# A late stage for the last 68 query columns of 16-head attention

## What was changed

The pair loop works on the first 512 query columns only: 4 query tiles, 8 reductions and 16 exponentials a pair. The last 68 columns of all 16 heads are their own stage. Their row maxima are two further "late pairs" of the first pass (16 reductions over 68 partitions, each of four pairs' two halves), of which all but two are issued within the loop. Their second pass has 8 items of 4 exponentials of 4 x 68 columns: 5 exponentials stand in the chain, 3 behind its norm, and the other 24 between the steps of the first two layer tiles. Their values, denominators, projection (with a new operand `wo_rest`), update and norm stand among steps 1 to 3 of the layers. The chain runs over 512 columns in two pieces instead of 580 in three. The gates are now made by GpSimd, and the raw x is turned early and kept by ScalarE. The value projections of tiles 2 to 4 move from the first step into steps 2 to 4, the shift products move from step 1 to step 2, and most of the warming matmuls in and behind the loop are gone.

```diff
+HALF = CH // 2
 REST = OWN - CH
+MQ = CH // P
 H, HD = 16, 8
...
-PIECES = ((0, P), (P, HALF), (HALF, OWN))
+PIECES = ((0, P), (P, CH))
+UPDATES = ((0, P), (P, HALF), (HALF, CH))
 
 EARLY = 16
 OPENING = (3, 4, 3)
-WARM = 2
-TAIL = (1, 3)
-GAPS = 3
 FIRST_GAPS = 2
-FILL = (2, 3, 4)
+FILL = 4
 DRAIN = (1, 1, 1, 1)
 
-FP = 2 * QT
+FP = 2 * MQ
+LATE_PAIRS = 2
+STEPS = FP * (PAIRS + LATE_PAIRS)
 FIRST_WARM = (2, 5, 6)
 TURN_FIRST = 2
 HEAD_START = 4
 LEAD = 6
 UK = 4
 UNITS = KT // UK
-UNIT_SLOTS = 2 * UK + 2
+UNIT_SLOTS = 2 * UK
 BY_PICK = 2
 SLOTS = UNITS * UNIT_SLOTS
...
 RING = 2
-TURNED = 2 * PARTS * QT
+TURNED = 2 * PARTS * MQ
+
+QUAD = 4
+REST_SPREAD, REST_ATTENDED, REST_CENTRED, REST_VAR = range(1, 5)
+REST_KEPT, REST_DEN_LOGGED, REST_INVERTED, REST_SQUARED, REST_LOGGED, REST_ROOTED = range(1, 7)
+REST_CONTEXT_READY, REST_UPDATED, REST_SCALED, REST_INPUT_READY = range(1, 5)
+ITEMS = UNITS * PAIRS // 2
...
-def den_pos():
-
-    return score_pos(PAIRS - 1, SLOTS - 1) + 1
+TAIL_ORDER = (("lift", 0), ("lift", 1), ("rest", 0), ("den", 0), *(("rest", i) for i in range(1, 2 * QUAD)),
+              ("turn", 0), *(("rest", i) for i in range(2 * QUAD, ITEMS * QUAD)))
+
+
...
+
+
+def unit_of(t):
+
+    p, k = divmod(t, FP)
+    if p >= PAIRS:
+        return MQ * (p - PAIRS) + k // 2, slice(CH, OWN), k % 2
+    q, half = divmod(k, 2) if p else (k % MQ, k // MQ)
+    return p, slice(q * P, (q + 1) * P), half
...
 def period_steps(p):
 
     first = FP + (LEAD + FP * p if p else HEAD_START)
-    steps = list(range(first, max(first, min(FP + LEAD + FP * (p + 1), FP * PAIRS))))
+    steps = list(range(first, FP + LEAD + FP * (p + 1)))
     shares = max(len(steps), FP)
...
             def place_rows(p):
                 sp.wait_ge(bank_read, turn_pos(p) + 1)
                 for a in range(2):
-                    sp.dma_start(q_stack[SIDE * a + SROWS:SIDE * a + HROWS, p, :],
-                                 max_rows[TURNED // 2 * a:TURNED // 2 * (a + 1), p % 2, :]
+                    to, n = q_stack[SIDE * a + SROWS:SIDE * a + HROWS], P
+                    if p < PAIRS:
+                        to = to[:, p, 0:CH]
+                    else:
+                        to, n = to[:, MQ * (p - PAIRS):MQ * (p - PAIRS + 1), CH:OWN], REST
+                    sp.dma_start(to, max_rows[TURNED // 2 * a:TURNED // 2 * (a + 1), p % 2, 0:n]
                                  ).then_inc(rows_placed[p % 2], 16)
 
...
@@ -489,7 +515,9 @@
                     sp.dma_start(dst, src, allow_slow_non_contiguous=True).then_inc(layer_loaded, 16)
                 if p:
                     pack(p - 1)
+            place_rows(PAIRS)
             pack(PAIRS - 2)
+            place_rows(PAIRS + 1)
 
...
+            def make_gates():
+
...
+                nc.gpsimd.tensor_scalar(x_t[:, :], x_t[:, :], ga_bias[:, 0:1], None, ALU.add).then_inc(x_based, 1)
 
             def make_table():
             split_max(0)
-            for p in range(PAIRS - 1):
-                split_max(p + 1)
+            split_max(1)
+            make_gates()
+            for p in range(2, PAIRS):
+                split_max(p)
             make_table()
+            for p in range(PAIRS, PAIRS + LATE_PAIRS):
+                split_max(p)
 
...
             def first_pass(t, a):
-                p, k = divmod(t, FP)
-                q, half = tile_and_half(p, k)
+                p, cols, half = unit_of(t)
                 if a:
 
                     after(pe, ring_read, t - 1)
-                    if k == 0 and p >= BY_PICK:
+                    if t % FP == 0 and BY_PICK <= t // FP < PAIRS:
                         pe.wait_ge(stacked[p], FILL_INC)
-                    elif p and t <= FP + 2:
-                        pe.wait_ge(second_kept, k + 2)
+                    elif FP <= t < FP + 2:
+                        pe.wait_ge(second_kept, t - FP + 2)
+                    elif t == FP * PAIRS:
+                        pe.wait_ge(second_kept, len(SECOND_PICKS))
+                        pe.wait_ge(first_q_kept, 2)
                 rows = head_rows(a, SROWS)
-                mm = nc.tensor.matmul(ring[t % 2][:, a, :], q_stack[rows, p, q * P:(q + 1) * P],
+                mm = nc.tensor.matmul(ring[t % 2][0:cols.stop - cols.start, a, :], q_stack[rows, p, cols],
                                       k_stack[rows, p, half * CH:(half + 1) * CH], start=True, stop=True)
                 if not a:
                     mm.then_inc(ring_filled, 1)
...
                 mm.then_inc(weighed, 1)
 
+            def rest_scores(i):
+
+                _, _, p, a, u = rest_part(i)
+                at, rows = tail_pos("rest", i), head_rows(a, HROWS)
+                pe.wait_ge(bank_read, at + 1 - BANKS)
+                if i == 0:
+                    pe.wait_ge(rows_placed[PAIRS % 2], placed(PAIRS))
+                elif i == ITEMS * QUAD // 2:
+                    pe.wait_ge(rows_placed[(PAIRS + 1) % 2], placed(PAIRS + 1))
+                for k in range(UK):
+                    kt = UK * u + k
+                    mm = nc.tensor.matmul(ps_score[at % BANKS][:, k * REST:(k + 1) * REST],
+                                          k_stack[rows, p, kt * P:(kt + 1) * P], q_stack[rows, p, CH:OWN],
+                                          start=True, stop=True)
+                mm.then_inc(bank_filled, 1)
+
+            def rest_values(j):
+
+                g, u = divmod(j, UNITS)
+                pe.wait_ge(bank_read, tail_pos("rest", QUAD * j + QUAD - 1) + 1)
+                if j == 0:
+                    pe.wait_ge(out_kept, PAIRS)
+                for k in range(UK):
+                    for c in range(QUAD):
+                        mm = nc.tensor.matmul(ps_out[32 * c:32 * c + VW, g * REST:(g + 1) * REST],
+                                              v_slots[:, UK * u + k, QUAD * g + c, :], rest_probs[:, j % 2, c, k, :],
+                                              start=(u == k == 0), stop=(u == UNITS - 1 and k == UK - 1))
+                mm.then_inc(rest_weighed, 1)
+
             def last_denominators():
-                at = den_pos()
+                at = tail_pos("den", 0)
                 pe.wait_ge(out_kept, PAIRS)
-                after(pe, bank_read, at + 1 - BANKS)
+                pe.wait_ge(bank_read, at + 1 - BANKS)
                 nc.tensor.matmul(ps_score[at % BANKS][:, 0:HALF], den_spread[:, :], head_out[:, (PAIRS - 1) % 2, :],
                                  start=True, stop=True).then_inc(bank_filled, 1)
 
-            def lift_denominators():
-
-                pe.wait_ge(raw_kept, 1)
-                pe.wait_ge(lift_loaded, 32)
+            def lift_denominators(b):
+
+                at = tail_pos("lift", b)
+                pe.wait_ge(lift_loaded, 16 * 3)
                 for i in range(2):
                     pe.wait_ge(outs_packed[i], 64 * ((PAIRS - i) // 2))
-                for b in range(2):
-                    nc.tensor.matmul(ps_lift[b][0:PACKED, 0:HALF], den_lift[:, :], packed[:, b * HALF:(b + 1) * HALF],
-                                     start=True, stop=True).then_inc(lifted, 1)
-
-            def turn_raw():
-
-                pe.wait_ge(ring_read, FP * PAIRS)
-                for k in range(QT):
-                    mm = nc.tensor.transpose(ring[1][:, k // 4, (k % 4) * P:(k % 4 + 1) * P], x_tok[:, k, :],
-                                             identity[:, :])
+                pe.wait_ge(bank_read, at + 1 - BANKS)
+                nc.tensor.matmul(ps_score[at % BANKS][0:PACKED, 0:HALF], den_lift[:, :],
+                                 packed[:, b * HALF:(b + 1) * HALF], start=True, stop=True).then_inc(bank_filled, 1)
+
+            def turn_raw(m):
+
+                for k in ((0, 1, 2, 3), (4,))[m]:
+                    mm = nc.tensor.transpose(ps_raw[m][:, (k % 4) * P:(k % 4 + 1) * P], x_tok[:, k, :], identity[:, :])
                 mm.then_inc(raw_turned, 1)
-                pe.wait_ge(wo_loaded, 16 * 4)
 
             def project_context():
 
+                pe.wait_ge(ring_read, STEPS - 1)
                 for b in range(2):
                     pe.wait_ge(packed_ready, b + 1)
                     nc.tensor.matmul(ps_attn[b][:, 0:HALF], wo_packed[:, :], packed[:, b * HALF:(b + 1) * HALF],
                                      start=True, stop=False)
...
                 steps = period_steps(p)
                 for g in range(SLOTS // 2):
-                    if 2 * g == TURN_AT and p + 1 < PAIRS:
+                    if 2 * g == TURN_AT:
                         turn_max(p + 1)
                     scores(p, 2 * g)
                     for t in steps[g]:
                         for a in (1, 0):
                             first_pass(t, a)
                     scores(p, 2 * g + 1)
-                    if not (p or g // (UK + 1)):
+                    if not (p or g // UK):
+                        pe.wait_ge(out_cleared, 1)
                         keep_warm(FIRST_GAPS, ps_out)
                     for group in value_groups(p, g):
```

(232 more changed lines are left out.)

295 lines of the change are left out of this document (165 added, 130 removed).

## The computation

```python
def local(x, wqkv, q_scale, k_scale, wo, ln_g, ln_b, w1, b1, w2, b2):   # one of 2 layers, 8 heads of 64
    q, k, v = heads(shift_token(x) @ wqkv)          # shift_token: the second 64 channels one token late
    q, k = rotary_xpos(l2norm(q) * q_scale, l2norm(k) * k_scale)
    x = x + local_attention(q * 8.0, k, v) @ wo     # each token sees itself and the 64 before it
    h = layernorm(shift_token(x)) * ln_g + ln_b
    a, g = split(h @ w1 + b1)
    return x + (a * gelu(g)) @ w2 + b2              # hidden width 341

sa, ca, ga, sb, cb, gb = split(silu(c) @ wmod)      # c (4, 128)
ga, gb = sign(ga) * max(|ga|, 0.25), sign(gb) * max(|gb|, 0.25)
h = layernorm(x) * (1 + ca) + sa                    # x (4, 1024, 128), 16 heads of 8
scores = (h @ Wq + bq) @ (h @ Wk + bk).T / sqrt(8)  # by head, 1024 x 1024
x = x + ga * ((softmax(scores) @ (h @ Wv + bv)) @ Wo + bo)
h = layernorm(x) * (1 + cb) + sb
x = x + gb * local(local(h, ...), ...)                # the two layers in turn
```

## Baseline

| engine | busy us | share of the span |
|---|---|---|
| TensorE (PE) | 250.5 | 91% |
| VectorE (DVE) | 222.9 | 81% |
| ScalarE (ACT) | 198.6 | 72% |
| GpSimd (POOL) | 42.4 | 15% |

### One profiled run, no edit

The page is one execution under the profiler, slowest core; times in us unless marked ns, Lnnn a source line. Parts: engine busy times, 40 slices in busy tenths (PEclk is TensorE's granted clock), DMA queues, the critical chain, the costliest instruction groups (busy, mean ns, idle before and its releaser), DMA issues.

```text
span 275.2 us, 6208 instructions; the slowest of 8 cores (273.4 to 275.2 us)
## 1 busy us (share of the span) xinstructions
PE 250.5 (91%) x2368; PEld 135.2 (49%) x2368; DVE 222.9 (81%) x372; ACT 198.6 (72%) x403; POOL 42.4 (15%) x81
## 2 busy tenths in 40 slices
PE   8899899899999999999897978889999999989975
PEld 3336222222222222233445456677776777767854
DVE  4669999999999999410389789899999999997652
ACT  2463577889999899988463265787797887948983
POOL 3000101011010110650003303303203032030000
PEclk9999999999999999999999799999999999999999
DMA  6465210535243200000015001000101011010000
GB/s 132 126 230 154 81 35 4 153 138 155 54 119 105 75 26 23 1 8 6 2 26 130 0 2 39 2 4 0 24 17 42 2 39 31 11 41 2 2 20 24
DMA packets 12396, 14.37 MB, mean 52 GB/s; under 512 B 2753, under 2 KB 9225, under 8 KB 12361
## 3 DMA queue, kind: packets, MB, share of 16 engines
q1 hardware_dynamic: 11935, 13.71, 18.2%
q10 hardware_dynamic: 432, 0.27, 0.5%
HBM read 8.11 MB, written 2.85 MB: 40 GB/s over the span
## 4 chain that ended last, share of the span: by engine, by line
DVE 40%; PE 38%; ACT 13%; issue 5%; DMA 3%; POOL 0%; SPq 0%; ACTq 0%; DVEq 0%; POOLq 0%
DVE half_max L1524 27%; PE big L732 5%; PE big L931 3%; PE big L719 3%; DMA x_tok<-in_x 3%; PE big L879 3%; PE big L977 2%; PE big L908 2%; PE big L958 2%; PE big L1009 2%; DVE top L1654 2%; PE big L944 2%; PE big L1026 2%; PE big L924 2%; ACT probs L1249 1%
## 5 line engine op out<-in xcount | busy, mean ns | idle before, releaser
L1524 DVE TENSOR_REDUCE half_max<-big 128x2 f32<-128x1024 f32 x80 | 91.9, 1219 | 2.7 <-PE big L676 2.6
L1249 ACT ACTIVATE probs<-big 128x512 f32<-128x512 f32 (+1 forms) x160 | 80.0, 557 | 11.8 <-PE big L719 10.3
L719 PE MATMUL big<-q_stack,k_stack 51*128 51x512 bf16 (+1 forms) x256 | 47.1, 287 | 2.1 <-DMA q_stack<-max_rows 1.2
L732 PE MATMUL big<-probs,v_slots 128*16 128x290 f32 x512 | 43.3, 412 | 0.3 <-ACT probs L1249 0.2
L676 PE MATMUL big<-k_stack,q_stack 48*128 48x512 bf16 x160 | 40.2, 383 | 3.0 <-DVE half_max L1524 3.0
L413 POOL TENSOR_TENSOR turn_sin<-unit,table 128x512 f32<-128x512 f32 x19 | 24.6, 1317 | 100.6 <-DVE unit L1625 100.6
L719 PEld LDWEIGHTS big<-q_stack,k_stack 51*128 51x128 bf16 x256 | 14.4, 94 | 34.9 <-ACT probs L1249 30.6
L879 PE MATMUL big<-wqkv,x_in 128*128 128x512 f32 x40 | 19.2, 603 | 1.8 <-DVE unit L1625 1.4
L732 PEld LDWEIGHTS big<-probs,v_slots 128*16 128x16 f32 x512 | 8.6, 94 | 23.7 <-issue 19.7
L685 PE MATMUL big<-identity_bf 128*128 128x512 bf16 x52 | 15.6, 396 | 1.0 <-DVE sim_probs L1660 0.7
L676 PEld LDWEIGHTS big<-k_stack,q_stack 48*128 48x128 bf16 x160 | 9.1, 93 | 10.7 <-DVE half_max L1524 6.8
(11 more groups left out here) (184 smaller groups left out, 457.7 us busy)
## 6 DMA issues: line engine op xcount, KB each, us to landing
v_mix<-v_aug SPq DMA_DIRECT2D x20, 130.0 KB, 2.3
wqkv<-in_L_ffn_wqkv SPq DMA_DIRECT2D x2, 768.0 KB
k_stack<-k_rows SPq DMA_DIRECT2D x12, 96.0 KB
k_rows<-parts SPq DMA_DIRECT2D x2, 384.0 KB, 3.4
q_stack<-q_rows SPq DMA_DIRECT2D x12, 60.0 KB
w<-in_L_ffn_w SPq DMA_DIRECT2D x1, 682.0 KB
rope<-in_rope SPq DMA_DIRECT2D x1, 640.0 KB
x_tok<-in_x SPq DMA_DIRECT2D x2, 256.0 KB, 5.4
```

The lines of the kernel that those rows point to most:

```text
L719: mm = nc.tensor.matmul(ps_score[at % BANKS][:, cols], k_stack[rows, p, kt * P:(kt + 1) * P], q_stack[rows, p, own], start=True, stop=True)
L732: mm = nc.tensor.matmul(ps_out[at:at + VW, 0:HALF], v_slots[:, kt, 2 * p + a, :], probs[:, (UNITS * p + u) % RING, k, a, b * HALF:(b + 1) ...
L1249: nc.scalar.activation(dst, src, ACT.Exp, scale=ATT_SCALE).then_inc(bank_read, 1)
L1524: nc.vector.tensor_reduce(half_max[:, p % 2, half, :, q], ring[t % 2][:, :, :], AX.X, ALU.max).then_inc(ring_read, 1)
```

## On the chip

Run time went up by 2.6%.

The kernel takes 285.28 us after the change (median of 5, 284.5 to 289.44) and 277.4 us before it in the same comparison: a ratio of 1.0259 (95% interval 1.023 to 1.0289). That ratio is not the quotient of the medians, since it leaves out executions in which the cores of one die were slower than the others at a lower clock (three of these five). The forecast was 269 us. The profiled execution took 284.52 us; the page shows its slowest core.

What follows compares the result with a forecast made beforehand. VectorE's row-maximum reductions were taken to bound the pair loop: 15.5 us won there less 8.5 given back is net 7 us, or 270 us, taken as 269 as warm-up matmuls and shift products leave the tiles; range 262 to 275.5 us.

Steps and rivals of the forecast that it cites:

- The gain in the loop: Pair loop: late columns' reductions run beside the last pairs, engines balanced, loop ending near 113.5 us; 15.5 us won.
- The chain: Behind the loop, to the first layer input: five late exponentials, the 80th reduction and a transpose cost 2.5 us.
- The late exponentials in the first two tiles: First two layer tiles: 27 exponentials (10.7 us) fall mainly where ScalarE idled; TensorE passes their products in order; 4.5 us charged.
- The late columns' small chain: Late columns' denominator, projection and norm: 1.5 us charged.
- a gain of 1 us: First layer tiles: old warm-up matmuls and shift products leave them, so 269 us is taken instead of 270.
- The rival that was named: Late products' waits land ahead of similarity products: first three tiles lose 14 us, loop gains only 11; 280.5 us, slower 0.08.

## Looking back

### Why the prediction was wrong

**Main cause.** The kernel went from 277.4 to 285.3 us, where 269 was forecast, for two reasons. First, the loop won nearly what it was meant to win, 14.9 us on the best core, but the stages behind it gave back 15.7 us on that same core (span 273.4 us before, 274.2 us after): 3.6 in the chain, 5.6 to the first score maximum of tile 0, 5.8 in the next two tile steps and 0.6 behind (each rounded). The late work stands in queues that run in order, and what stands behind it waits. Second, the granted clock of TensorE now falls behind the loop on most cores, and the slowest core, which is the time, ended 8.5 us after the best one (282.7 us); before, the cores lay within 1.8 us. The forecast charged 8.5 us for the first and nothing for the second.

**The gain in the loop: right.** The step said that VectorE's 80 reductions bound the loop, that the last pair's 17 us of exponentials without them could be filled, and that the loop would end 15.5 us earlier (its own end of 113.5 us, taken from 129.3, makes 15.8). The last exponential started 14.9 us earlier on core 1 and 14.3 us on core 3.

**The chain: the term was too small.** 2.5 us were charged for five exponentials, the 80th reduction and a transpose; the chain grew by 3.6 us (10.2 to 13.8 us) at full clock. At its start TensorE sits idle, without an instruction to blame in the profile, and the packing transfers of the last but one pair were issued only from 110.6 us on. Core 1, TensorE and then the DMA queue:

```profile
112.95 0.41 PE L730 MATMUL big<-k_stack,q_stack 48*68 48x512 bf16 x2
114.94 1.10 PE L831 MATMUL big<-packed,den_lift 126*126 126x256 f32 x4 [1.58 <-issue]
```

```profile
109.06 1.51 SPq L458 DMA_DIRECT2D q_stack<-max_rows  x2
110.62 3.01 SPq L468 DMA_DIRECT2D packed<-head_out  x4
```

The likely reading is that the shorter loop ends before they land, and that they queue behind the new late pair's rows. This was read from the traces and not tested.

**The late exponentials in the first two tiles: the term was too small.** 4.5 us were charged, on the ground that ScalarE had idle gaps of 2.6, 2.3 and 4.8 us there. The gaps existed, but the score products of the late items go through three banks, so that the fourth of each item waits until an exponential has read a bank; the similarity products of tile 0 stand behind them on TensorE, and ScalarE takes the late exponentials up only behind its own work for the tile. What TensorE waited for on core 3 of the changed kernel, from 126 to 185 us (in all, times, longest):

```profile
PE big L799 <- ACT rest_probs L1394: 4.9, 6, 1.9
```

With the clock held there by added warming matmuls, the stretch from the first layer projection to the first score-maximum reduction of tile 0 was 21.9 us on all eight cores, against 16.3 us before; with 24 of the late exponentials and their scores left out it was 16.4 to 17.0 us. So they cost about 5.5 us at full clock, and without them the kernel took 275.6 us, 0.5% less than before, against 2.6% more with them.

**The late columns' small chain: sized wrong, and the real cost unseen.** 1.5 us were charged; the two steps from tile 0's score maximum to tile 2's grew by 5.8 us (19.3 to 25.1 us) on the best core. The forecast took the shift products (which make the feed-forward biases) for gone from these tiles. They had only moved, from layer step 1 to the end of step 2, and VectorE's addition that uses them from step 1 to step 3, behind two rotations and the late norm; TensorE's first output projection stands behind both. Leaving out 11 of the 12 shift products gained nothing (285.2 us, tile 1 to tile 2 still 14.8 us on the best cores), since TensorE then waited 3.06 us for VectorE's addition instead. Moving products and addition early again shortened that step to 11.3 us on all cores and brought the kernel to 280.5 us. Of the 5.8 us, then, 1.5 us is low clock (the step takes 14.8 us on the best core and 13.3 us on one whose clock stayed full in it), 2.0 us is this order, and 2.3 us is left for the small chain and the rest, which were not taken apart. The Trainium skill, "PSUM — Partial Sum Buffer", section "Engine vs sequencer instructions", says that VectorE's and ScalarE's queues are strict FIFO and that matmuls start and complete in program order; by that rule one operation placed late holds all behind it on two engines, and the trace agrees (those 3.06 us were released by an addition of 0.23 us).

**The clock: left out.** The forecast took the departure of the warming matmuls for part of a gain of 1 us. Taking 21 of them out of the kernel before, with nothing else, made it 1.2% slower (280.2 us) and brought its cores from 0.99 or more to about 0.975 of the clock; from first to last exponential its loop took 95.9 us on core 1 instead of 93.3. In the changed kernel the clock was at 0.60 from 170 to 180 us on the slowest core, and the same layer projection took nearly twice as long there as on a core with full clock (core 3, then core 6):

```profile
168.71 3.76 PE L988 MATMUL big<-wqkv,x_in 128*128 128x512 f32 x4
```

```profile
167.09 1.96 PE L988 MATMUL big<-wqkv,x_in 128*128 128x512 f32 x4
```

Putting 25 warming matmuls into the changed kernel, all behind the loop, returned six of eight cores to 273.9 to 275.6 us and the time to 281.5 us. The Trainium skill, "TensorE: Matmul & The Clock Gate", section "Part 1: The HAM clock gate", says that the slow level is the resting state, that activity releases it, and that its outcome varies between runs of one kernel; the runs agree, as core 6 of the changed kernel had a mean clock of 0.975 in one execution and 0.946 in another. It also puts the penalty of the ramp to full clock below 1% of a usual span; the falls in mid-kernel measured here cost more, 1.2% in the kernel before and up to 8.5 us, 3%, between two cores of the changed one.

**The rival that was named** (the late products' waits ahead of the similarity products, the loop winning 11 us and the first tiles losing 14: 280.5 us, at a chance of 0.08; its terms make 280.1) had a part of the mechanism and was given too small a chance. Those waits were 5.6 of the 11.4 us that the tiles lost on the best core; the order at the output projection and the clock are not in it. The tiles lost 17 us on the slowest core, counted from the first layer projection to the maximum reduction of tile 2 (35.6 us before; 47.0 and 52.6 us after), while the loop gained more than that rival allowed.

**What stays open.** Moving the shift products early and warming TensorE together gave 278.6 us, 0.7% above before. Its clock still fell on most cores, and on its slowest one within the loop. No run put the warming matmuls of the loop's opening back: the changed kernel and all its variants had 0.50 to 0.68 of the clock at 30 to 40 us on every core, 1.00 before. In the kernel before, the loss of all 21 made the loop 2.6 us longer; what it costs in the changed loop was not measured. So how much the change would be worth at full clock on all cores is not known; the best cores of the two kernels with the early bias addition, 270.2 and 271.1 us, against 273.4 us before, are the only hint.

### What to carry to other kernels

Work moved out of a bound stage into "idle" time behind it should be priced by the hand-overs it adds, not by its busy time alone: count, for each inserted item, which engine must wait for which before it may issue what it already could. When an order is shuffled, look up every small operation that another engine's big one waits for, and keep it where it was. And a matmul that computes nothing may be what keeps the clock: price its removal by the granted clock of that stretch, and read all cores, since the slowest is the time.

### What the runs showed of the hardware

The granted clock differed between cores that ran the same program in the same execution: at 140 to 150 us of the changed kernel it was 1.00 on core 1 and 0.81 on core 3, and spans of one execution lay between 274.2 and 282.7 us, where before the change they lay within 1.8 us. In the kernel with 25 added warming matmuls six cores kept 1.00 from 110 to 270 us and two did not. Without the warming matmuls in its opening, the loop ran at 0.50 to 0.68 of the clock at 30 to 40 us on all eight cores of the changed kernel and of its five variants, and at 0.56 to 0.83 on those of the kernel before without them.
